# The first token tiles of a macaron block on eight cores: one load queue for two tiles, the LayerNorm weight inside the first, and a new order of statistics and low parts

## The chip, the cores and the metric

One Trainium2 chip, all 8 cores, each with its own program instance and no talk between them. The metric is device microseconds of the slowest core. Kernels are compared by the median over runs: 298.73 us for the kernel before (three runs, 298.31 to 298.83 us).

## The reference

A block of three residual steps on `x` of shape (2, 512, 512), fp32: half a feed-forward, attention, half a feed-forward.

```
x = x + 0.5 * ffn(layernorm(x));  x = x + attn(layernorm(x));  x = x + 0.5 * ffn(layernorm(x))
layernorm(x) = (x - mean) / sqrt(var + 1e-5)
ffn(x):  nx = x * rsqrt(mean(x^2) + 1e-5) * ln_w          # ln_w: 512 values
         (silu(nx @ gate.T) * (nx @ up.T)) @ down.T       # inner size 1792
attn(x): qkv = x @ w_qkv; 32 query heads on 8 key heads of 128, causal, bias -slope * sqrt(distance); softmax; @ w_o
```

## The kernel before

Each core has one batch of 512 tokens in four tiles of 128 rows, its own tokens first, and computes the first feed-forward for all 512. All matmuls keep fp32 accuracy by splitting each operand in a rounded high part (`..._hi`, type fp32r) and the rest (`..._lo`), and summing three products: high by high, low by high, high by low. Weights come as panels of 128 x 1024 floats (512 KB) over SyncE's queue (SP) into a ring of five buffers `raw`; one engine rounds a panel to its high part, another subtracts to get the low part, and the ring buffer is free again after that. `STREAM` is the order of panels; the first are gate and up of chunk 0 (`gu` 0), `gu` 1, `gu` 2 and `d` 0.

Everything is written by hand: each engine has one list of instructions, in order, and waits on semaphores. This case is about the first 21 us, the start of the first feed-forward:

- SP (lines 365 to 374) issues loads: token tile 0, the gate half and the up half of panel 0, token tile 2, panel `gu` 1, token tile 3, then further panels. The load of stream number 6 waits also for `second_low`.
- ScalarE (ACT, lines 561 to 585) issues the loads of token tile 1 and of the LayerNorm weight `lnw_col` from its own queue, loads its table, and waits for the weight. Then it copies the transposed tiles 0 and 1 from PSUM, scaled by the weight (`n_high`, line 493: four pieces of 128 x 128 each tile), rounds the two halves of `gu` 1 (lines 571, 572), makes the statistics of tile 3 (lines 574 to 581), and does `n_high` of tiles 2 and 3.
- VectorE (DVE, lines 790 to 817) makes the statistics of tiles 0 and 1 (lines 672, 676), normalises tile 0 (line 683), rounds the gate half of panel 0 (line 798), normalises tile 1, rounds the up half (line 801), makes the low parts of tiles 0 and 1 (line 694), the statistics of tile 2, the low part of `gu` 1's up half (line 810), and normalises tiles 2 and 3.
- GpSimd (POOL, lines 403 to 429) computes 1/sqrt of each tile's variance (`rstd_of`: lines 388 and 391; lines 424 and 427 for tile 3), the low parts of panel 0's two halves, each as soon as its rounding is there (line 415), and the low part of `gu` 1's gate half (line 419), which comes ahead of tile 2's 1/sqrt.
- TensorE (PE, lines 1142 to 1181) runs `WARM_UP` matmuls on zeros (line 1139; 16, 2 and 2 of them) around the transposes of tiles 0 and 1 (line 946), and then, for "early" tokens (tiles 0 and 1), chunk 0 (lines 980, 990) and chunk 1 (lines 985, 980, 990), with the transposes of tiles 2 and 3 in between; then the "late" tokens, and from there on the regular loop over chunks, whose matmuls stand on lines 923 to 925.

The part of TensorE's list up to the late tokens:

```python
pe.wait_ge(first_high, 2)
both(0, gu_hi, n_hi, early, ...)      # waits for tile 1's high rows, k by k
both(0, gu_hi, n_lo, early, ...)
pe.wait_ge(first_low, 1);  high_low(0, 0, early);  ready(("gu", 0));  high_low(0, 1, early)
pe.wait_ge(second_high, 1);  high_high(1, 0, early)
pe.wait_ge(high_done, 1);  high_high(1, 1, early);  both(1, gu_hi, n_lo, early)
turn(2);  pe.wait_ge(second_low, 1);  high_low(1, 0, early)
turn(3);  ready(("gu", 1));  high_low(1, 1, early)
```

Of the kernel before, what the change touches and what calls it, by code (L numbers as in the profile page):

```python
# [7 lines left out]
F32 = mybir.dt.float32  # L8
# [9 lines left out]
P = 128  # L18
# [22 lines left out]
WARM_UP = (16, 2, 2)  # L41
# [55 lines left out]
def low_count(panel):  # L97

    mine = panel in LOW_ON_DVE
    return sum((p in LOW_ON_DVE) == mine for p in STREAM[:NUMBER[panel] + 1])  # L100
# [13 lines left out]
def macaron_program(nc, x_in, w_gu, w_d, ln_w, w_k, w_v, w_q, w_o, dist_in, out):  # L114
    ctx = ExitStack()
    with ctx:
# [21 lines left out]
        lnw_col = place("lnw_col", [P, KT], F32)  # L138
# [10 lines left out]
        row_total = place("row_total", [P, 2], F32)  # L149
        x_own = place("x_own", [P, D], F32)  # L150
# [111 lines left out]
        def vector_stats(idx):  # L262

            return idx + (idx < QT - 1)

        lnw_in, dist_in_sem, out_written = (sem(n) for n in ("lnw_in", "dist_in", "out_written"))
        ident_filled, ident_made, gate_in = (sem(n) for n in ("ident_filled", "ident_made", "gate_in"))
        second_high, second_low = sem("second_high"), sem("second_low")
        tile3_summed, tile3_mean, tile3_squared = (sem(n) for n in ("tile3_summed", "tile3_mean", "tile3_squared"))
# [68 lines left out]
        def _(sp):  # L338
# [16 lines left out]
            def load(panel):  # L355
# [4 lines left out]
                if w == RING + 1:  # L360
                    sp.wait_ge(second_low, 1)
# [6 lines left out]
            sp.dma_start(x_tile(2), x_rows[:, 2, :]).then_inc(x_in_sem[2], 16)  # L368
            load(STREAM[1])
            sp.dma_start(x_tile(3), x_rows[:, 3, :]).then_inc(x_in_sem[3], 16)  # L370
# [12 lines left out]
        def _(pool):  # L383
# [34 lines left out]
            pool.wait_ge(second_high, 1)  # L418
            pool.tensor_tensor(gu_lo[0][:, 1, 0, :, :], raw[1][:, 0:D], f(gu_hi[0][:, 1, 0, :, :]),
                               ALU.subtract).then_inc(second_low, 1)  # L420
            rstd_of(2, 1)

            pool.wait_ge(tile3_squared, 1)
            pool.tensor_scalar(spread[:, 3:4], moments[:, 3, 1:2], (1.0 + EPS) / D, EPS * EPS, ALU.mult,
                               ALU.add).then_inc(spread_done, 1)
            pool.wait_ge(spread_done, 4)
# [494 lines left out]
        def _(pe):  # L921
# [391 lines left out]
            down2(NPAIR - 1)  # L1313


_INS = ["x", "w_gu", "w_d", "ln_w", "w_k", "w_v", "w_q", "w_o", "dist"]


def core_tokens(share):
# [56 lines left out]
```

## Time and profile before

| | us |
|---|---|
| median of three runs | 298.73 |
| the profiled execution | 298.41 |
| its span, slowest core (core 0) | 296.6 |
| spans of the eight cores | 295.6 to 296.6 |
| PE busy, core 0 | 291.5 (98%) |
| POOL, ACT, DVE busy, core 0 | 158.7, 163.0, 140.5 |

The span runs from a core's first instruction to its last; the time of a run has 1.8 us around it (298.41 less 296.6). TensorE is busy nearly all the time. What isn't matmul of the computation lies at the two ends: some 9 to 11 us at the start, in which PE runs matmuls on zeros and waits, and about 2.6 us after the last matmul.

### The profile page before, as it was taken

Reading aid. Unit: us, or ns where it says so; the run is one execution under the profiler, and the core shown is the slowest. Engines: PE = TensorE matmul, PEld = TensorE weight load, DVE = VectorE, ACT = ScalarE, POOL = GpSimd, SP = SyncE. Lnnn points to the kernel's source line nnn. Section 1 sums busy time; section 2 is a strip of 40 time slices with the busy share of each in tenths; the row PEclk is TensorE's granted clock in tenths of the full one; section 3 lists DMA queues with packets and bytes.
Section 4 is the critical chain, followed back from the end, with each engine's and each line's share of the span. In section 5 each row is a group of like instructions: output and inputs, shape, how many; then the busy total and the mean of one; then the engine's idle time right before and its main releaser. Section 6 shows DMA issues by size and latency. Waiting matters only on the chain.

```text
span 296.6 us, 4116 instructions; the slowest of 8 cores (295.6 to 296.6 us)
## 1 busy us (share of the span) xinstructions
PE 291.5 (98%) x1548; PEld 249.4 (84%) x1548; DVE 140.5 (47%) x283; ACT 163.0 (55%) x321; POOL 158.7 (54%) x89
## 2 busy tenths in 40 slices
PE   8999999999999999999999999999999999999996
PEld 8888888888888888878888888898989898878875
DVE  4775311101111113683456636664565758366663
ACT  2666242233535443245695777747865858686551
POOL 3645715266785852236098097725955174479400
PEclk9999999999999999999999999999999999999999
DMA  6955614233364644003146338460767246257911
GB/s 178 314 183 172 189 65 139 75 98 124 135 197 101 201 141 141 2 0 87 56 129 175 123 105 243 150 212 24 223 180 206 79 147 207 73 152 239 260 59 35
DMA packets 12259, 41.68 MB, mean 141 GB/s; under 512 B 1488, under 2 KB 1744, under 8 KB 12240
## 3 DMA queue, kind: packets, MB, share of 16 engines
q1 hardware_dynamic: 11952, 41.16, 45.5%
q8 instruction: 12, 0.20, 0.3%
q10 hardware_dynamic: 288, 0.26, 0.3%
q14 instruction: 7, 0.06, 0.1%
HBM read 41.16 MB, written 0.26 MB: 140 GB/s over the span
## 4 chain that ended last, share of the span: by engine, by line
PE 87%; DMA 6%; POOL 4%; ACT 1%; DVE 1%; SPq 1%; issue 0%; ACTq 0%
PE bank L923 22%; PE bank L924 22%; PE bank L925 22%; POOL gu_lo L401 3%; DMA raw<-w_gu_dram 3%; PE bank L1092 3%; PE bank L1127 3%; DMA raw<-w_d_dram 2%; PE bank L1128 2%; PE bank L1132 2%; PE bank L1107 1%; PE bank L1115 1%; PE bank L1051 1%; PE bank L946 1%; PE bank L980 1%; PE bank L1109 1%
## 5 line engine op out<-in xcount | busy, mean ns | idle before, releaser
L401 POOL TENSOR_TENSOR gu_lo<-raw,gu_hi 128x1024 fp32r<-128x1024 f32 x18 | 46.1, 2565 | 43.6 <-ACT gu_hi L484 43.6
L401 POOL TENSOR_TENSOR wq_lo<-raw,wq_hi 128x1024 fp32r<-128x1024 f32 x16 | 38.4, 2421 | 37.0 <-ACT wq_hi L484 37.0
L716 DVE TENSOR_TENSOR hf<-bank,silu 128x512 f32<-128x512 f32 x14 | 9.7, 690 | 65.6 <-ACT silu L504 65.6
L923 PE MATMUL bank<-n_hi,gu_hi 128*128 128x512 f32 (+1 forms) x104 | 39.6, 381 | 0.0
L924 PE MATMUL bank<-n_lo,gu_hi 128*128 128x512 f32 (+1 forms) x104 | 39.6, 381 | 0.0
L925 PE MATMUL bank<-n_hi,gu_lo 128*128 128x512 f32 (+1 forms) x104 | 39.6, 381 | 0.0
L504 ACT ACTIVATE silu<-bank 128x512 f32<-128x512 f32 x14 | 8.4, 597 | 47.7 <-PE bank L925 46.9
L923 PE MATMUL bank<-d_hi,h_hi 128*128 128x512 f32 (+1 forms) x72 | 28.3, 393 | 0.0
L925 PE MATMUL bank<-d_hi,h_lo 128*128 128x512 f32 (+1 forms) x72 | 27.7, 384 | 0.0
L924 PE MATMUL bank<-d_lo,h_hi 128*128 128x512 f32 (+1 forms) x72 | 27.6, 384 | 0.0
L484 ACT CAST gu_hi<-raw 128x1024 fp32r<-128x1024 f32 x22 | 22.8, 1051 | 3.6 <-DMA raw<-w_gu_dram 3.6
L925 PEld LDWEIGHTS bank<-n_hi,gu_lo 128*128 128x128 f32 x104 | 19.6, 188 | 3.8
L923 PEld LDWEIGHTS bank<-n_hi,gu_hi 128*128 128x128 f32 x104 | 19.6, 188 | 3.7
L924 PEld LDWEIGHTS bank<-n_lo,gu_hi 128*128 128x128 f32 x104 | 19.6, 188 | 3.6
L541 ACT ACTIVATE scores<-scores,neg_max 128x512 f32<-128x512 f32 (+3 forms) x32 | 17.8, 559 | 6.7 <-DVE neg_max L758 6.7
L758 DVE CUSTOM_DVE_ANT_0 scores<-bank,dist 128x512 f32<-128x512 f32 (+3 forms) x32 | 14.4, 486 | 12.4 <-PE bank L925 12.4
L775 DVE TENSOR_TENSOR pt_lo<-bank,pt_hi 128x512 fp32r<-128x512 f32 (+2 forms) x24 | 13.2, 554 | 13.5 <-ACT pt_hi L550 13.3
L770 DVE TENSOR_SCALAR scores<-scores,row_inv 128x512 f32<-128x512 f32 (+3 forms) x32 | 19.3, 661 | 0.4
L923 PE MATMUL bank<-wv_hi,n_hi 128*128 128x256 f32 x64 | 18.1, 284 | 0.0
L924 PE MATMUL bank<-wv_lo,n_hi 128*128 128x256 f32 x64 | 18.1, 283 | 0.0
L925 PE MATMUL bank<-wv_hi,n_lo 128*128 128x256 f32 x64 | 18.1, 283 | 0.0
L401 POOL TENSOR_TENSOR wo_lo<-raw,wo_hi 128x1024 fp32r<-128x1024 f32 x7 | 16.9, 2412 | 0.0
(187 smaller groups left out, 745.8 us busy)
## 6 DMA issues: line engine op xcount, KB each, us to landing
raw<-w_gu_dram SPq DMA_DIRECT2D x23, 512.0 KB, 4.3
raw<-w_q_dram SPq DMA_DIRECT2D x16, 512.0 KB, 4.4
raw<-w_o_dram SPq DMA_DIRECT2D x16, 512.0 KB, 4.6
raw<-w_d_dram SPq DMA_DIRECT2D x12, 512.0 KB, 5.1
raw<-w_k_dram SPq DMA_DIRECT2D x4, 512.0 KB, 4.5
raw<-w_v_dram SPq DMA_DIRECT2D x4, 512.0 KB, 3.7
raw<-w_gu_dram SPq DMA_DIRECT2D x2, 256.0 KB, 5.1
x_others<-x_dram SPq DMA_DIRECT2D x2, 256.0 KB, 7.8
```

The lines of the kernel that those rows point to most:

```text
L401: pool.tensor_tensor(lo, raw[w % RING][:, :], f(hi), ALU.subtract).then_inc(low_pool_done, 1)
L484: act.copy(panel_parts(panel)[0], raw[w % RING][:, :]).then_inc(high_done, 1)
L541: act.activation(s, s, ACT.Exp, bias=neg_max[:, g % 2, t:t + 1], scale=-1.0, accum_out=row_sum[:, g % 2, t:t + 1]).then_inc(exp_done, 1)
L716: dve.tensor_tensor(hf[c % 2][:, :], ffn_u[c % 2][:, :], silu[c % 2][:, :], ALU.mult).then_inc(h_done, 1)
L758: dve.tensor_tensor_reduce(scores[g % 2][:, SCORE_AT[t]:SCORE_AT[t + 1]], s_bank[u % 2][:, 0:w], dist[:, SEQ - w:SEQ], SCALE * 2.0 ** -g, ...
L770: dve.tensor_scalar(s, s, row_inv[:, g % 2, t:t + 1], None, ALU.mult).then_inc(probs_ready, 1)
L775: dve.tensor_tensor(pt_lo[g % 2][:, part], pt_bank[(3 * g + n) % 2][:, 0:PT_AT[n + 1] - PT_AT[n]], f(pt_hi[g % 2][:, part]), ALU.subtract) ...
L923: pe.matmul(dst, w_hi, m_hi, start=first, stop=False)
L924: pe.matmul(dst, w_hi, m_lo, start=False, stop=False)
L925: return pe.matmul(dst, w_lo, m_hi, start=False, stop=last)
L1092: ins = pe.transpose(dst[:, at * P:(at + 1) * P], scores[g % 2][:, SCORE_AT[t] + j * P:SCORE_AT[t] + (j + 1) * P], ident[:, :])
L1127: pe.matmul(y_bank[:, :], flat(o_hi[g % 2], h), w_hi[:, h, :], start=False, stop=False, skip_group_check=True)
```

## The change

- Token tile 1 is loaded by SP behind tile 0, not by ACT. The LayerNorm weight is appended to the rows of `x` on the host (516 floats a row), so it comes with tile 0 into a tile `x_and_lnw`, and ACT issues no load. The other tiles are read as the first 512 floats of such rows.
- VectorE normalises tiles 0 and 1 one after the other, and then rounds gate half and up half. GpSimd's two low parts of panel 0 wait for both roundings.
- The statistics of tile 3 move from ACT to VectorE, directly behind those of tile 2, ahead of the normalisation of tile 2. GpSimd's 1/sqrt of tile 3 is like that of the others.
- The low part of `gu` 1's gate half moves from GpSimd to VectorE, between the normalisations of tiles 2 and 3; the up half's comes behind the normalisation of tile 3. The load of stream number 6 thus waits for the second of them.
- 13 matmuls on zeros instead of 16 ahead of the first transposes.

```diff
-WARM_UP = (16, 2, 2)
+WARM_UP = (13, 2, 2)
...
-            sp.dma_start(x_tile(0), x_rows[:, 0, :]).then_inc(x_in_sem[0], 16)
+            sp.dma_start(x_and_lnw[:, :], x_rows[:, 0, :]).then_inc(x_in_sem[0], 16)
+            sp.dma_start(x_tile(1), x_rows[:, 1, 0:D]).then_inc(x_in_sem[1], 16)
             sp.dma_start(raw[0][:, 0:D], w_gu[0][:, 0:D]).then_inc(gate_in, 16)
...
             pool.wait_ge(xn_done, 2)
+            pool.wait_ge(first_high, 2)
             for m in range(2):
-                pool.wait_ge(first_high, m + 1)
                 ins = pool.tensor_tensor(gu_lo[0][:, 0, m, :, :], ...)
-            pool.wait_ge(second_high, 1)
-            pool.tensor_tensor(gu_lo[0][:, 1, 0, :, :], ...).then_inc(second_low, 1)
             rstd_of(2, 1)
-            pool.wait_ge(tile3_squared, 1)
-            ...
+            rstd_of(3, 1)
...
-            act.dma_start(x_tile(1), x_rows[:, 1, :]).then_inc(x_in_sem[1], 16)
-            act.dma_start(lnw_col[:, :], ln_w).then_inc(lnw_in, 16)
...
-            act.wait_ge(lnw_in, 16)
+            act.wait_ge(x_in_sem[0], 16)
             n_high(0)
             n_high(1)
...
-            act.wait_ge(x_in_sem[3], 16)
-            act.activation(xc[0][:, :], x_tile(3), ACT.Copy, accum_out=row_total[:, 0:1])...
-            ... (four instructions: sum, two scalings, sum of squares)
             n_high(2)
...
-            normalise(0)
+            for a in range(2):
+                normalise(a)
             dve.wait_ge(gate_in, 16)
             dve.tensor_copy(gu_hi[0][:, 0, 0, :, :], raw[0][:, 0:D]).then_inc(first_high, 1)
-            normalise(1)
             dve.wait_ge(raw_in[0], 16)
             dve.tensor_copy(gu_hi[0][:, 0, 1, :, :], raw[0][:, D:PANEL]).then_inc(first_high, 1)
-            dve.wait_ge(lnw_in, 16)
             n_low(0)
             n_low(1)
-            dve.wait_ge(x_in_sem[2], 16)
-            stats(2)
-            aggregate(2)
+            for a in range(2, QT):
+                dve.wait_ge(x_in_sem[a], 16)
+                stats(a)
+                aggregate(a)
+            normalise(2)
+            dve.wait_ge(second_high, 1)
+            dve.tensor_tensor(gu_lo[0][:, 1, 0, :, :], raw[1][:, 0:D], ...).then_inc(low_dve_done, 1)
+            normalise(3)
             dve.wait_ge(high_done, 1)
             dve.tensor_tensor(gu_lo[0][:, 1, 1, :, :], raw[1][:, D:PANEL], ...).then_inc(low_dve_done, 1)
-            normalise(2)
-            dve.wait_ge(x_in_sem[3], 16)
-            normalise(3)
             n_low(2)
...
-            pe.wait_ge(second_low, 1)
+            pe.wait_ge(low_dve_done, 1)
             high_low(1, 0, early)
```

## Rows read from the trace of the kernel before

**Rows 1.** Spans and granted clock of the cores; three of eight.
```profile
core 0: 296.6 us, clock 0.999
...
core 3: 296.5 us, clock 1.000
core 4: 296.5 us, clock 1.000
```

**Rows 2.** Stretch 20.7 to 270 us, core 0: length, busy us by engine, clock, DMA.
```profile
20.70:270.00 249.30, 249.26 (x1310) 212.80 (x1309) 112.99 (x233) 140.65 (x275) 141.93 (x69) 1.00 0.43 132
```

**Rows 3.** Timeline, core 3: start us, length us, engine, line, operation, tiles, count.
```profile
1.11 5.91 PE L1139 MATMUL bank<-q_first 128*128 128x128 f32 x32 [1.11 <-DVE q_first L790]
...
5.94 0.69 DVE L672 BATCH_NORM_STATS2 stat<-x_own 128x6 f32<-128x512 f32 x1 [4.89 <-DMA x_own<-x_dram]
...
7.90 0.55 DVE L683 TENSOR_SCALAR xn<-x_own,moments,rstd 128x512 f32<-128x512 f32 x1 [0.26 <-POOL rstd L391]
...
8.59 0.63 PE L946 MATMUL bank<-ident,xn 128*128 128x128 f32 x4 [1.58 <-DVE xn L683]
8.89 0.55 DVE L683 TENSOR_SCALAR xn<-x_others,moments,rstd 128x512 f32<-128x512 f32 x1
...
9.33 2.17 ACT L493 ACTIVATE n_hi<-bank,lnw_col 128x128 fp32r<-128x128 f32 x8 [6.12 <-PE bank L946]
9.36 0.42 DVE L801 CAST gu_hi<-raw 128x512 fp32r<-128x512 f32 x1
...
10.87 1.19 PE L980 MATMUL bank<-n_hi,gu_hi 128*128 128x256 f32 x8 [0.27 <-ACT n_hi L493]
...
21.35 0.28 PE L923 MATMUL bank<-n_hi,gu_hi 128*128 128x256 f32 x1
```

**Rows 4.** Timeline, core 4, the same columns.
```profile
11.92 0.62 ACT L571 CAST gu_hi<-raw 128x512 fp32r<-128x512 f32 x1 [1.79 <-DMA raw<-w_gu_dram]
...
12.62 1.30 POOL L419 TENSOR_TENSOR gu_lo<-raw,gu_hi 128x512 fp32r<-128x512 f32 x1 [1.35 <-ACT gu_hi L571]
...
14.01 0.51 POOL L388 TENSOR_SCALAR spread<-moments 128x1 f32<-128x1 f32 x1
...
16.84 0.66 PE L946 MATMUL bank<-ident,xn 128*128 128x128 f32 x4
...
21.19 0.28 PE L923 MATMUL bank<-n_hi,gu_hi 128*128 128x256 f32 x1
```

**Rows 5.** Timeline, core 0, the same columns.
```profile
7.67 1.27 POOL L415 TENSOR_TENSOR gu_lo<-raw,gu_hi 128x512 fp32r<-128x512 f32 x1 [0.66 <-DVE xn L683]
...
7.82 1.40 DVE L801 CAST gu_hi<-raw 128x512 fp32r<-128x512 f32 x1 [0.23 <-DMA raw<-w_gu_dram]
...
12.77 1.37 DVE L810 TENSOR_TENSOR gu_lo<-raw,gu_hi 128x512 fp32r<-128x512 f32 x1 [0.67 <-ACT gu_hi L572]
...
20.86 0.28 PE L923 MATMUL bank<-n_hi,gu_hi 128*128 128x256 f32 x1
...
24.13 0.69 DVE L718 TENSOR_TENSOR h_lo<-hf,h_hi 128x512 fp32r<-128x512 f32 x1 [0.69 <-ACT h_hi L506]
```

**Rows 6.** DMA issues up to 2.1 us, core 3: count, KB each, median us to landing.
```profile
raw<-w_gu_dram SPq DMA_DIRECT2D x2, 256.0 KB, 6.5
x_own<-x_dram SPq DMA_DIRECT2D x1, 256.0 KB, 5.1
x_others<-x_dram ACTq DMA_DIRECT2D x1, 256.0 KB, 5.3
lnw_col<-ln_w_dram ACTq DMA_DIRECT2D x1, 2.0 KB, 6.6
```

**Rows 7.** The same for tile 0 in core 0.
```profile
x_own<-x_dram SPq DMA_DIRECT2D x1, 256.0 KB, 3.3
```

**Rows 8.** DMA issue of tile 3 (at 3.11 us), core 4, the same columns.
```profile
x_others<-x_dram SPq DMA_DIRECT2D x1, 256.0 KB, 9.5
```

**Rows 9.** Chain of waits, core 0, near the end: start us, length us, what.
```profile
274.45 7.38 DMA raw<-w_d_dram
```

More of the change, by code:

```diff
@@ L99, in low_count @@
     mine = panel in LOW_ON_DVE
-    return sum((p in LOW_ON_DVE) == mine for p in STREAM[:NUMBER[panel] + 1])
+    return sum((p in LOW_ON_DVE) == mine for p in STREAM[:NUMBER[panel] + 1]) + (mine and NUMBER[panel] >= NUMBER["gu", 1])
 def job_list():
@@ L111, with macaron_program @@
 JOB, JOBS = job_list()
-def macaron_program(nc, x_in, w_gu, w_d, ln_w, w_k, w_v, w_q, w_o, dist_in, out):
+def macaron_program(nc, x_in, w_gu, w_d, w_k, w_v, w_q, w_o, dist_in, out):
     ctx = ExitStack()
@@ L148, in macaron_program @@
         table_warm = place("table_warm", [P, 4], F32)
-        row_total = place("row_total", [P, 2], F32)
-        x_own = place("x_own", [P, D], F32)
+        x_and_lnw = place("x_and_lnw", [P, D + KT], F32)
+        x_own, lnw_col = x_and_lnw[:, 0:D], x_and_lnw[:, D:D + KT]
         n_at = cursor[0]
@@ L262, in vector_stats @@
         def vector_stats(idx):
-            return idx + (idx < QT - 1)
-        lnw_in, dist_in_sem, out_written = (sem(n) for n in ("lnw_in", "dist_in", "out_written"))
+            return idx + 1
+        dist_in_sem, out_written = (sem(n) for n in ("dist_in", "out_written"))
         ident_filled, ident_made, gate_in = (sem(n) for n in ("ident_filled", "ident_made", "gate_in"))
-        second_high, second_low = sem("second_high"), sem("second_low")
-        tile3_summed, tile3_mean, tile3_squared = (sem(n) for n in ("tile3_summed", "tile3_mean", "tile3_squared"))
+        second_high = sem("second_high")
         x_in_sem = [sem(f"x_in{a}") for a in range(QT)]
@@ L972, in gate_or_up, with both @@
                 return ins
-            def both(c, weights, rows, tokens, rows_in=None, first=False):
+            def both(c, weights, rows, tokens, rows_in=None, first=False, last=(False, False)):
                 for k in range(KT):
@@ L980, in both @@
                         pe.matmul((ffn_g, ffn_u)[m][c][:, tokens], weights[0][:, c, m, k, :], rows[:, k, tokens],
-                                  start=first and k == 0, stop=False)
+                                  start=first and k == 0, stop=last[m] and k == KT - 1)
             def high_high(c, m, tokens):
@@ L986, in high_high, with high_low @@
                               stop=False)
-            def high_low(c, m, tokens):
+            def high_low(c, m, tokens, last=True):
                 for k in range(KT):
                     ins = pe.matmul((ffn_g, ffn_u)[m][c][:, tokens], gu_lo[0][:, c, m, k, :], n_hi[:, k, tokens],
-                                    start=False, stop=k == KT - 1)
+                                    start=False, stop=last and k == KT - 1)
                 return ins
@@ L1345 @@
     w_d = np.ascontiguousarray(down.T.reshape(NPAIR, 2, P, D).transpose(0, 2, 1, 3)).reshape(NPAIR, P, PANEL)
-    ln_w = np.ascontiguousarray(np.asarray(L0_ffn_ln_w).reshape(KT, P).T)
+    ln_w = np.tile(np.asarray(L0_ffn_ln_w).reshape(KT, P).T, (QT, 1))
     qkv = np.asarray(L0_attn_w_qkv)
@@ L1356 @@
     w_o = np.ascontiguousarray(wo).reshape(2 * NG, P, PANEL)
-    shared = {"w_gu": w_gu, "w_d": w_d, "ln_w": ln_w, "w_k": w_k, "w_v": w_v, "w_q": w_q, "w_o": w_o}
+    shared = {"w_gu": w_gu, "w_d": w_d, "w_k": w_k, "w_v": w_v, "w_q": w_q, "w_o": w_o}
     order = [core_tokens(j) for j in range(SHARES)]
@@ L1362 @@
         b, j = divmod(core, SHARES)
-        arrays = dict(shared, x=np.ascontiguousarray(x[b][order[j]]), dist=tables[j])
+        arrays = dict(shared, x=np.concatenate([x[b][order[j]], ln_w], axis=1), dist=tables[j])
         maps.append({f"{n}_dram": arrays[n] for n in _INS})
```

24 lines of the change are left out of this document (5 added, 19 removed).

## The prediction

> **What bounds the kernel now.** I read the page first: TensorE is busy 98% of the span. Then the spans of the cores, to see who sets the time: cores 0, 3 and 4 are level within 0.1 us [rows 1], at full clock. Then the regular stretch: from 20.7 to 270 us PE is busy 249.26 of 249.30 us [rows 2], so nothing can be won there and nothing that is late there shows. The reader is to see that the first matmul of line 923 is a milestone: it starts at 20.86, 21.35 and 21.19 us in cores 0, 3 and 4 [rows 3 to 5], and the span less this is 275.7, 275.15 and 275.3 us. Two cores that start the regular loop 0.16 us apart end 0.1 us apart. Core 0 loses some 0.5 us more, late: its chain of waits has a panel that took 7.38 us from issue to landing at 274 us [rows 9]. So the sum is: milestone of each core, plus 275.2 (core 0: 275.7), and the largest counts.
>
> What sets the milestone differs by core. In core 3 it is the arrival of the tokens: tile 0 lands at 5.9 us (0.79 + 5.1) [rows 6], its statistics begin at 5.94, normalising at 7.90, the transpose at 8.59, ACT's high rows at 9.33 and the first real matmul at 10.87 [rows 3]; from there PE has work without a break, 10.48 us of it, up to 21.35. In core 4 it is panel `gu` 1: it lands just ahead of 11.92, ACT rounds its gate half, GpSimd subtracts from 12.62 for 1.30 us, and only then does tile 2's 1/sqrt begin (14.01), which leads to the transpose of tile 3 at 16.84; the milestone is 4.35 us behind that [rows 4].
>
> **The change part by part.**
>
> **Loads.** The same bytes are ahead of every transfer as before; what changes is their order. Before, tiles 0 and 1 shared the DMA engines and landed 0.2 us apart, at 5.9 and 6.1 us in core 3 [rows 6]. Now tile 0 goes alone. For it I bound the landing by 4.1 us, which core 0 has even when shared (0.79 + 3.3) [rows 7], and 5.9, unchanged; I take some 4.5, since core 3's late landing is that of two tiles together. Tile 1 is issued one slot of SP later and can't land before the bytes of both are in: I take the 6.1 of before, with 4.3 and 7.3 as ends (a tile that lands right behind core 0's tile 0; and one that shares the fate of the third transfer, the gate half, part of the pair whose median landing is 6.5 us after issue in the same rows). The weight's own landing at 7.8 us (1.23 + 6.6) [rows 6] lay ahead of ACT's start at 9.33 and cost core 3 nothing; its cover would be gone now, but it comes with tile 0.
>
> **From tokens to the first matmul.** From the start of a tile's statistics to its normalising are 1.96 us (5.94 to 7.90), normalising takes 0.55, the transpose starts 0.14 later and ACT 0.74 behind that [rows 3]. Tile 1 is no longer queued behind tile 0's statistics or the gate half's rounding: statistics at 6.12, normalised 8.08 to 8.63, transpose 8.77, high rows from 9.51, the first piece 0.27 us later (2.17 for eight), and 0.26 until PE starts: 10.04 us. PE's other conditions: the two roundings, which now stand behind the normalisation, 8.63 + 2 x 0.42 [rows 3] = 9.47 us, so the cover of the gate half's rounding is gone but in core 3 nothing follows from it; and the pace of ACT from the transpose of tile 0, 2.28 us (8.59 to 10.87), with tile 0 at 4.5 + 2.67 = 7.2 us: 9.5 us. So core 3's first real matmul is at 10.04 instead of 10.87, 0.83 us earlier, its milestone 20.5, its span 295.7 us.
>
> **Fewer matmuls on zeros.** They take 5.91 us for 32 records in core 3 [rows 3] (0.18 a record in the mean), so six records fewer end about 0.6 to 1.1 us sooner. They hold up the transpose only where tile 0 is early. Their cost can be on the other side: see the rivals.
>
> **GpSimd behind both roundings.** In core 0 the rounding of the up half took 1.40 us, beside GpSimd's subtraction that began 0.15 us before it [rows 5]; in core 3, where VectorE was first, 0.42 us [rows 3]. The new wait takes this 1 us out of core 0's chain. Behind the wait stand GpSimd's two low parts, 2.6 us from the second rounding: ready at 9.47 + 2.7 = 12.2 us in core 3. PE wants the second 2.9 us into its own list, at 12.9. Hidden, with 0.7 us to spare, less in cores where the roundings come last.
>
> **Tile 2, tile 3 and the low parts of `gu` 1.** For core 4 the chain over GpSimd's 1.30 us goes. What is late next is tile 3: VectorE now can't normalise tile 2 before tile 3 is in, at 12.6 us (3.11 + 9.5) [rows 8]. Then statistics and aggregation, 0.9 (0.69 and 0.18), until 13.5; normalise tile 2, 0.55, 14.05; low part of the gate half 0.69 to 1.37 us, by the same operation with VectorE alone and beside GpSimd [rows 5]: 14.75 to 15.4; normalise tile 3: 15.3 to 16.0. Transpose of tile 3 at 15.4 to 16.1 instead of 16.84 [rows 4]: 0.7 to 1.4 us earlier, the milestone 19.8 to 20.4, the span 295.1 to 295.7. I take the lower half of the low part's price, 20.1, since GpSimd has only the small 1/sqrt of tile 3 then. Core 0's chain is of this kind, and a gain of 0.8 to 1.4 gives 19.5 to 20.1 + 275.7 = 295.2 to 295.8. ACT drops its statistics of tile 3 and has nothing to do in that time; the panel with stream number 6 is issued behind the second low part, later than before, but is used in the regular loop, where PE waits for nothing.
>
> Here a shared resource speaks against the move. Rows first: GpSimd's tiny operation on 128x1 took 0.51 us at 14.01 [rows 4], beside a VectorE subtraction like the one that took 1.37 [rows 5]. The Trainium skill (SBUF — State Buffer, Who interferes with whom) says that a VectorE instruction with two SBUF inputs and a GpSimd instruction that reads SBUF lock each other out for a whole instruction. The trace agrees. By that rule tile 3's 1/sqrt and the moved low part would queue up, and the sum would be the upper end of the range just given.
>
> **The sum.** The largest of 295.7 (core 3), 295.1 to 295.7 (core 4) and 295.2 to 295.8 (core 0) is about 295.6, against 296.6: 1.0 us less. The profiled execution took 298.41, so it would be 297.4; the median of the runs, 0.3 above it, becomes 298.73 - 1.0 = 297.7 us.
>
> The Trainium skill (DMA: Bandwidth & Descriptors, How a descriptor splits into AXI transactions) says that a row which doesn't start on a multiple of 256 bytes costs one more transaction; rows of 516 floats mostly don't. By it the token loads would be about an eighth longer, an estimate of 0.1 us a tile. No row here shows it.
>
> **The rivals.**
>
> *Tile 1 is late on the shared queue* (ends slower). It is second in line and SP issues it 0.45 us later; if its landing is like the gate half's, 7.6 to 7.8 us in such a core, the first matmul is at 3.94 behind it, 11.6, the milestone 22.1 and the time 299.4. It decides from a landing at 6.9 us on; between 6.6 and 6.9 the gain is under 0.3. For it: stragglers of up to 2 us exist, core 3 against core 0. Against: the bytes ahead of tile 1 are the same. Chance 0.10, and 0.08 for the half way, 298.5.
>
> *The clock rises late.* The granted clock went to its upper level during the matmuls on zeros in every core I looked at; with 13 of them and a pause behind, one core may still be at 1.2 GHz when real work starts. Each us of dense work at the lower level costs half a us; if all of the work of chunk 0 (3.3 us at the upper level) runs at the lower, 3.3 us are lost less the slack: about 300. Chance 0.04.
>
> *The lock takes over.* If the low parts on VectorE take 1.37 both, and tile 3's 1/sqrt waits for the first, tile 3 is normalised 0.7 us later than the upper end: milestone 21.0, time 298.4 to 298.5. Chance 0.10.
>
> *It doesn't do what it says.* What is won at the start is lost again late, as with core 0's slow panel at 274 us, because loads now have less time in which PE covers them. PE would show new idle time past 21 us; time 298.2 to 298.8. Against: rows 2, and cores with different milestones keep their distance. Chance 0.08.
>
> The forecast itself: 0.60.
>
> **How the numbers follow.** A measurement of this kernel can tell about 0.2%, 0.6 us. The forecast runs from 297.1 (tile 1 early in all cores, short low part) to 298.2. With half of the half-way cases inside, the range is 297.0 to 298.7. Faster by over 0.2% is below 298.13: 0.58 from the forecast and 0.06 from the upper edges of the lock and the loss later, 0.64. Slower is above 299.33: 0.10 from tile 1 or the clock. Within 0.2%: 0.26.
>
> **What would show it.** Right: the first matmul on line 980 in the slowest core near 10.0 us and never past 10.4; the rounding of the up half 0.42 us in all cores; line 923 first at 20.5 us or earlier in all; the distance from there to the end unchanged at 275.2. Tile 3's statistics wait for its landing, and the low part of the gate half is at 0.7 to 1.2 us. Wrong: tile 1 landing later than 6.6 us in any core; the records of matmuls on zeros at the slow pace to their end; idle time of PE between the transposes of tiles 2 and 3; new waits of PE past 21 us.

## The result, and the profile after

Ten runs of each gave medians of 297.48 us (after) and 298.78 us (before): 1.30 us less. Two runs of each were in a slower state, with a die at a lower clock; all ratios leave such runs out, and here the ratio is 0.9955, with a 95% interval of 0.9937 to 0.9974. The profiled execution of the changed kernel took 297.92 us.

Spans of the cores, three of eight (the others 294.4 to 294.8), against [rows 1]:

```profile
core 0: 294.3 us, clock 1.000
...
core 2: 295.2 us, clock 1.000
...
core 7: 296.1 us, clock 1.000
```

The order of the cores is another: 0, 3 and 4, level at 296.5 before, are now at 294.3 to 294.6, and core 7 stands 0.9 us above the next. The regular stretch of core 7, and below it the 26 us behind it; the columns are those of [rows 2]:

```profile
20.40:270.00 249.60, 249.51 (x1311) 213.03 (x1311) 107.16 (x233) 141.71 (x275) 142.70 (x69) 1.00 0.42 133
270.00:296.00 26.00, 23.14 (x112) 18.66 (x110) 14.28 (x21) 11.01 (x19) 6.74 (x3) 1.00 0.48 140
```

PE has no more idle time in the regular stretch than before. So everything was won ahead of the milestone, which is now the first matmul of line 903. The timeline of core 7, the slowest, answers to [rows 3] and [rows 5]; the columns are the same:

```profile
1.10 5.92 PE L1119 MATMUL bank<-q_first 128*128 128x128 f32 x26 [1.10 <-DVE q_first L769]
...
3.64 0.69 DVE L651 BATCH_NORM_STATS2 stat<-x_and_lnw 128x6 f32<-128x512 f32 x1 [2.59 <-DMA x_and_lnw<-x_dram]
...
4.83 0.69 DVE L651 BATCH_NORM_STATS2 stat<-x_others 128x6 f32<-128x512 f32 x1 [0.28 <-DMA x_others<-x_dram]
...
6.81 0.66 PE L926 MATMUL bank<-ident,xn 128*128 128x128 f32 x4
...
7.35 0.42 DVE L778 CAST gu_hi<-raw 128x512 fp32r<-128x512 f32 x1
...
9.24 0.43 DVE L780 CAST gu_hi<-raw 128x512 fp32r<-128x512 f32 x1 [1.47 <-DMA raw<-w_gu_dram]
...
9.72 1.21 PE L960 MATMUL bank<-n_hi,gu_hi 128*128 128x256 f32 x8 [0.93 <-DVE gu_hi L780]
...
20.33 0.28 PE L903 MATMUL bank<-n_hi,gu_hi 128*128 128x256 f32 x1
```

Tile 0 is in at 3.6 us and tile 1 at 4.8, where core 3 had 5.9 and 6.1 before. Neither sets the first real matmul here. VectorE has rounded the gate half at 7.77 and waits 1.47 us for the *up half* of panel 0, rounds it in 0.43 us, and PE, idle for 0.93 us, starts at 9.72. DMA issues of this core up to 2.1 us (against [rows 6] and [rows 7]):

```profile
x_and_lnw<-x_dram SPq DMA_DIRECT2D x1, 258.0 KB, 2.8
x_others<-x_dram SPq DMA_DIRECT2D x1, 256.0 KB, 3.6
raw<-w_gu_dram SPq DMA_DIRECT2D x1, 256.0 KB, 4.5
```

The chain of waits of core 7 begins with the fourth transfer, and near its end is the counterpart of [rows 9] (start us, length us, what):

```profile
2.16 7.06 DMA raw<-w_gu_dram
...
264.67 9.13 POOL gu_lo L398 x3
273.82 7.45 DMA raw<-w_d_dram
```

From 20.33 to the end core 7 takes 275.74 us, while the other seven take 275.1 to 275.3. The half microsecond that core 0 lost late has moved to core 7, with a panel of the same kind: issued at 273.82, it took 7.45 us, and PE then paused 0.34 us at 284.11.

The chain that answers to [rows 4], in core 7, where panel `gu` 1 (12.03) and tile 3 (12.70) both come last of all cores:

```profile
12.05 0.62 ACT L558 CAST gu_hi<-raw 128x512 fp32r<-128x512 f32 x1 [2.30 <-DMA raw<-w_gu_dram]
...
13.72 0.41 POOL L385 TENSOR_SCALAR spread<-moments 128x1 f32<-128x1 f32 x1 [0.26 <-DVE moments L655]
...
14.00 0.68 DVE L789 TENSOR_TENSOR gu_lo<-raw,gu_hi 128x512 fp32r<-128x512 f32 x1
...
14.22 0.88 POOL L388 TENSOR_TENSOR rstd<-spread,half_power 128x1 f32<-128x1 f32 x1
...
15.13 0.55 DVE L662 TENSOR_SCALAR xn<-x_others,moments,rstd 128x512 f32<-128x512 f32 x1 [0.45 <-POOL rstd L388]
...
15.92 0.60 PE L926 MATMUL bank<-ident,xn 128*128 128x128 f32 x4
```

The lock that the prediction weighed is there: GpSimd's operations on 128x1 take 0.41 and 0.88 us beside VectorE's subtraction, against 0.19 and 0.55 elsewhere in this core, and VectorE, through with the subtraction at 14.68, waits 0.45 us until it can normalise tile 3. PE doesn't notice: its row at 15.92 has no idle time ahead of it.

Three numbers of each core tell the rest. The first real matmul is at 8.59 to 9.72 us (before: 9.30 to 10.87), the milestone at 19.05 to 20.33 (20.36 to 21.35), and between the two lie 10.38 to 10.82 us (10.48 to 11.5; PE stood idle 0.40 to 0.76 us ahead of tile 2's transpose in cores 0, 2 and 4). Two things thus changed: the tokens' chain is shorter, and the pause ahead of tile 2's transpose is gone.

The three cores that set the time before gained far more than the kernel: their spans fell by 2.3, 2.1 and 1.9 us (cores 0, 3 and 4). Core 7, at 295.7 us before, was not among them; its milestone moved from 20.51 to 20.33 only, its span is 0.4 us longer, and it sets the time of this execution.

### The profile page after: what moved, and what is told of

The parts are those of the page before. It is cut to its first block, busy times and chain, and to the rows that moved or that the text cites. A ratio compares the mean times of both kernels' runs of the same rounds, so it can differ in the third digit from the quotient of the medians.

```text
span 296.1 us, 4097 instructions; the slowest of 8 cores (294.3 to 296.1 us)
## 1 busy us (share of the span) xinstructions
PE 290.9 (98%) x1542; PEld 249.2 (84%) x1542; DVE 133.8 (45%) x286; ACT 161.6 (55%) x315; POOL 158.0 (53%) x88
## 4 chain that ended last, share of the span: by engine, by line
PE 88%; DMA 5%; POOL 3%; DVE 1%; ACT 1%; SPq 0%; issue 0%; ACTq 0%
PE bank L903 22%; PE bank L905 22%; PE bank L904 22%; POOL gu_lo L398 3%; PE bank L1072 3%; PE bank L1107 3%; DMA raw<-w_d_dram 3%; PE bank L1112 2%; PE bank L1108 2%; DMA raw<-w_gu_dram 2%; PE bank L960 2%; PE bank L1087 1%; PE bank L1095 1%; PE bank L1031 1%; PE bank L970 1%; PE bank L926 1%
## 5 line engine op out<-in xcount | busy, mean ns | idle before, releaser
L905 PEld LDWEIGHTS bank<-n_hi,gu_lo 128*128 128x128 f32 x104 | 19.6, 188 | 3.8
L904 PEld LDWEIGHTS bank<-n_lo,gu_hi 128*128 128x128 f32 x104 | 19.6, 188 | 3.7
L903 PEld LDWEIGHTS bank<-n_hi,gu_hi 128*128 128x128 f32 x104 | 19.6, 188 | 3.7
L473 ACT CAST wq_hi<-raw 128x1024 fp32r<-128x1024 f32 x16 | 16.3, 1071 | 0.0
```

What stands on the lines that cost most here:

```text
L473: act.copy(panel_parts(panel)[0], raw[w % RING][:, :]).then_inc(high_done, 1)
L903: pe.matmul(dst, w_hi, m_hi, start=first, stop=False)
L904: pe.matmul(dst, w_hi, m_lo, start=False, stop=False)
L905: return pe.matmul(dst, w_lo, m_hi, start=False, stop=last)
```

## The experiments

Ratios are to runs of the kernel before on the same chip (its medians there were 298.45, 298.97, 298.98 and 298.80 us), with 95% intervals. The first four kernels share one chip, the next four another, then three, then one. Compare across chips by the ratios, and with care: of these chips the changed kernel itself ran on the first only, so what a chip does to the ratio isn't known, and a difference of 0.1 or 0.2% between two groups isn't shown to come from the kernel.

**The changed kernel once more**, as the base of the next three.

> The changed kernel once more, unaltered, as the control for the others of this call. Expected: 297.4 us, 0.44% under the kernel before; milestones (first matmul of the regular loop) of the eight cores between 19.0 and 20.4 us, 275.1 to 275.3 us from there to the end, in one core at times 0.5 us more. The theory of the shared queue (token tiles 0 and 1 in order) says that tile 0 lands by 4.2 us and tile 1 by 5.3 us in every core.

Measured: 297.30 us, 0.9950 (0.9938 to 0.9962). Milestones 18.91 to 19.75 in the profile; the longest core's span is 295.26 us in the mean of the runs, against 296.77 for the kernel before. The result repeats.

**The loads as before** (the rest as changed, 13 matmuls on zeros).

```diff
+            act.dma_start(x_tile(1), x_rows[:, 1, 0:D]).then_inc(x_in_sem[1], 16)
+            act.dma_start(lnw_col, x_rows[:, 0, D:]).then_inc(lnw_in, 16)
...
-            act.wait_ge(x_in_sem[0], 16)
+            act.wait_ge(lnw_in, 16)
             n_high(0)
...
-            sp.dma_start(x_tile(1), x_rows[:, 1, 0:D]).then_inc(x_in_sem[1], 16)
```

> The changed kernel with the old loads: tile 1 and the LayerNorm weight come over ACT's queue, beside tile 0 on SP's. All else is as changed. Theory 1 (the tokens in order carry the early part of the gain): tiles 0 and 1 land together again, at 3.9 to 6.1 us, so the first real matmul is at 9.3 to 10.9 us, its slowest core about 1 us later than changed; 298.2 to 298.5 us, the mean core 0.5 us longer. Rival (the order of VectorE's and GpSimd's work carries all of it; the loads are only moved bytes): 297.4 us, as changed.

Measured: 299.40 us, 1.0032 (1.0018 to 1.0046): slower than before. Cores and clock in the profile:

```profile
core 0: 296.8 us, clock 0.994
...
core 3: 299.4 us, clock 0.987
core 4: 296.9 us, clock 0.994
...
core 6: 297.2 us, clock 0.994
```

Core 3 of that kernel, first its PE rows, then three stretches with the granted clock as third figure from the end:

```profile
9.85 1.09 PE L928 MATMUL bank<-ident,xn 128*128 128x128 f32 x4 [3.63 <-DVE xn L663]
...
13.14 2.05 PE L962 MATMUL bank<-n_hi,gu_hi 128*128 128x256 f32 x8
...
15.00 1.30 PE L962 MATMUL bank<-n_lo,gu_hi 128*128 128x256 f32 x8
```

```profile
6.30:8.90 2.60, 0.00 (x0) 0.00 (x0) 1.64 (x4) 0.00 (x0) 0.54 (x2) 0.94 1.01 312
9.00:15.40 6.40, 5.55 (x26) 5.58 (x27) 4.83 (x15) 3.30 (x10) 3.47 (x6) 0.50 1.02 336
15.50:24.30 8.80, 8.70 (x71) 8.41 (x71) 5.47 (x15) 4.05 (x10) 2.89 (x5) 1.00 0.42 140
```

This is the rival "the clock rises late", with a turn that I had not thought of: the clock had risen by 5.3 us. It *fell back* to 1.2 GHz at 8.60, while PE stood idle for 3.63 us behind the last matmul on zeros, since tile 0 landed only at 7.2, and it came back at 15.43. Eight matmuls on line 962 take 2.05 us at the lower level, and 1.19 at the upper in the kernel with 16 matmuls on zeros below; the row at 15.00 lies across the rise. In cores 0, 4 and 6 the clock fell behind pauses of 1.9 to 2.2 us (at 8.35, 8.95 and 8.71, just after PE had gone on to the transposes); behind pauses of 1.44 and 1.66 us, in cores 2 and 5, it stayed. Over all runs 20 of 96 core spans had a mean clock under 0.998, in 11 of the 12 runs, and none of 216 in the kernel before on this chip; on the other three chips the kernel before shows it too, in 11 of 640. The Trainium skill (TensorE: Matmul & The Clock Gate, The HAM clock gate) says that the throttled state is the default and that activity releases it; the trace agrees: in core 3 the clock fell with PE idle and rose again at 15.43 with PE at work.

**The late part as before**: tile 3's statistics on ACT, the low part of `gu` 1's gate half on GpSimd.

```diff
+            pool.tensor_tensor(gu_lo[0][:, 1, 0, :, :], raw[1][:, 0:D], ...).then_inc(second_low, 1)
             rstd_of(2, 1)
-            rstd_of(3, 1)
+            pool.wait_ge(tile3_squared, 1)
...
+            act.activation(xc[0][:, :], x_tile(3), ACT.Copy, accum_out=row_total[:, 0:1])...
```

> The changed kernel with the later part as before: statistics of tile 3 on ACT, the low part of panel gu 1's gate half on GpSimd ahead of tile 2's 1/sqrt. Loads, first roundings and warm-up are as changed. Theory 1 (two chains of equal length, tokens and panel gu 1; both must be shortened): the milestone is the landing of gu 1 plus 9.3 us, and with landings of 10.1 to 12.0 us the slowest core is at 21.2 us: about 298.3 us, nearly nothing gained in the slowest core, though the mean core gains 0.6 us. Rival (the tokens alone set the end): 297.4 us.

Measured: 298.00 us, 0.9979 (0.9962 to 0.9997). The pauses are back in six of eight cores, 0.26 to 0.98 us. Core 6:

```profile
11.65 0.62 ACT L570 CAST gu_hi<-raw 128x512 fp32r<-128x512 f32 x1 [2.33 <-DMA raw<-w_gu_dram]
...
12.35 1.30 POOL L420 TENSOR_TENSOR gu_lo<-raw,gu_hi 128x512 fp32r<-128x512 f32 x1 [0.21 <-ACT gu_hi L570]
...
14.91 0.55 DVE L682 TENSOR_SCALAR xn<-x_others,moments,rstd 128x512 f32<-128x512 f32 x1 [0.72 <-POOL rstd L392]
...
15.52 0.66 PE L944 MATMUL bank<-ident,xn 128*128 128x128 f32 x4 [0.57 <-DVE xn L682]
```

Tile 2's transpose stands 3.9 us behind `gu` 1's landing. This chain doesn't depend on the tokens of chunk 0; making those earlier only makes the pause longer.

**GpSimd behind each rounding, as before.**

```diff
-            pool.wait_ge(first_high, 2)
             for m in range(2):
+                pool.wait_ge(first_high, m + 1)
```

> The changed kernel with GpSimd's two low parts of panel 0 each behind its own rounding again. Theory (the two engines lock each other out): where GpSimd has begun on the gate half when the up half lands, VectorE's rounding of the up half takes 0.8 to 1.4 us instead of 0.43; the first real matmul moves up to 0.8 us later in those cores, none where the up half lands after GpSimd is through (9.1 us). Mean core 0.3 us longer, time 297.4 to 297.7 us. Rival (the wait is of no use since the landing of the up half hides it): 297.4 us and no rounding over 0.5 us.

Measured: 297.75 us, 0.9990 (0.9969 to 1.0011). Most of this loss is not the rounding: in 4 of the 12 runs one core had a mean clock of 0.994, and these took 298.86 to 300.31 us. The other eight took 297.59 us in the mean, beside 297.21 for the changed kernel on the same chip, so the rounding is worth some 0.4 us. Core 2:

```profile
7.85 1.27 POOL L412 TENSOR_TENSOR gu_lo<-raw,gu_hi 128x512 fp32r<-128x512 f32 x1 [1.06 <-DVE gu_hi L778]
8.10 1.30 DVE L780 CAST gu_hi<-raw 128x512 fp32r<-128x512 f32 x1 [0.39 <-DMA raw<-w_gu_dram]
...
9.45 1.22 PE L960 MATMUL bank<-n_hi,gu_hi 128*128 128x256 f32 x8 [0.93 <-DVE gu_hi L780]
```

The rounding takes 1.30 and 1.24 us in two cores and 0.70 in a third, always where GpSimd has begun first, and 0.42 in the others. The up half lands at 7.5 to 8.4, just when GpSimd would start, so which core is hit is a matter of 0.2 us. As the loads stand now this rounding is what the first real matmul waits for in such a core, and the wait is worth more than before.

**The loads as before, with 16 matmuls on zeros**, to take the clock out of it.

```diff
-WARM_UP = (13, 2, 2)
+WARM_UP = (16, 2, 2)
```

> The changed kernel with the old loads (tile 1 and weight on ACT's queue) and 16 matmuls on zeros instead of 13. With 13 of them and the old loads, four of eight cores paused 1.8 to 3.6 us ahead of the first transpose, fell to the lower level of the clock at 8.3 to 8.9 us and ran the start of the feed-forward at it, and the kernel took 299.4 us. Theory 1 (the short warm-up is only safe with early tokens; the old loads by themselves cost about 0.8 us): with 16 the clock stays up in all cores, 298.1 to 298.4 us. Rival (the old loads themselves put the clock at risk, whatever the warm-up): 299 us or more, and cores with a mean clock under 0.998.

Measured: 1.0022 (1.0005 to 1.0039). In the profile no clock fell, though core 4 paused for 2.10 us; in four other runs of this kernel one core's did (4 of 88 core spans, beside 4 of 272 in the kernel before).

```profile
1.11 5.25 PE L1121 MATMUL bank<-q_first 128*128 128x128 f32 x32 [1.11 <-DVE q_first L770]
8.46 0.63 PE L928 MATMUL bank<-ident,xn 128*128 128x128 f32 x4 [2.10 <-DVE xn L663]
```

Tile 0 landed at 4.3 to 6.1 and tile 1 at 5.0 to 6.3, the first real matmul was at 9.23 to 11.07, and the milestone 10.48 behind it in seven of eight cores. The seven runs in which no core's clock fell took 298.85 us in the mean, beside 298.92 for such runs of the kernel before. So the falls of the clock make this kernel slower than the one before; without them it is level with it, and with the loads as before nothing of the change is left as a gain.

**The changed kernel with 16 matmuls on zeros.**

> The changed kernel with 16 matmuls on zeros instead of 13. Theory 1: they last to 6.6 to 7.7 us, up to 8.1 us where the clock is late, and tile 0, normalised at 6.3 to 6.8 us, waits for them; ACT's eight high rows then set the first real matmul, 2.28 us behind the first transpose: 9.0 to 9.9 us instead of 8.3 to 9.7 us. Mean core 0.4 us longer, 297.5 to 297.8 us. Rival (the landing of the up half hides it): 297.3 us, mean core as changed.

Measured: 0.9971 (0.9959 to 0.9983). I had costed the shorter warm-up at nothing. By the ratios it is worth something like 0.2% (0.9950 and 0.9955 with 13), but the intervals touch and the chips differ, so the size isn't shown; the rows show only that the matmuls on zeros are now in the way. Core 2:

```profile
1.11 6.57 PE L1119 MATMUL bank<-q_first 128*128 128x128 f32 x32 [1.11 <-DVE q_first L769]
7.51 0.60 PE L926 MATMUL bank<-ident,xn 128*128 128x128 f32 x4
```

The matmuls on zeros end at 6.49 to 7.67 us and the first transpose is at 6.33 to 7.51, in all cores with no idle time ahead: where tile 0 is early, they hold it up. In the changed kernel they end at 6.09 to 7.02.

**The new loads alone, on the kernel before.**

> The kernel before with the new loads alone (tile 1 behind tile 0 on SP's queue, weight in tile 0's rows). Theory 1 (two chains): tiles 0 and 1 land by 4.2 and 5.5 us, the first real matmul is at 9.0 to 9.9 us; but the milestone is bound by the landing of panel gu 1 plus 9.3 us, so the slowest core is at 21.0 us or later: 298.1 to 298.4 us, 0.0 to 0.1% under the kernel before, mean core 0.3 to 0.5 us shorter. Rival (the loads carry the whole gain): 297.4 us.

Measured: 0.9982 (0.9968 to 0.9996). First real matmuls at 9.36 to 10.14 and milestones at 19.75 to 21.01; core 4 shows what takes the place of the tokens:

```profile
11.75 0.62 ACT L570 CAST gu_hi<-raw 128x512 fp32r<-128x512 f32 x1 [1.73 <-DMA raw<-w_gu_dram]
...
15.61 0.66 PE L944 MATMUL bank<-ident,xn 128*128 128x128 f32 x4 [0.90 <-DVE xn L682]
```

Loads alone give 0.2%, all without the loads gives nothing, both give 0.5%.

**An attempt to go further: the gate half's products first**, so that PE doesn't wait for the up half, with n's low part of tile 0 ahead of the up half's rounding.

```diff
             dve.tensor_copy(gu_hi[0][:, 0, 0, :, :], raw[0][:, 0:D]).then_inc(first_high, 1)
+            n_low(0)
...
+            for k in range(KT):
+                rows_ready(n_hi_done, 1, k)
+                pe.matmul(ffn_g[0][:, early], gu_hi[0][:, 0, 0, k, :], n_hi[:, k, early], ...)
-            both(0, gu_hi, n_hi, early, ...)
+            high_high(0, 1, early)
```

> The changed kernel, made to start on the gate half alone: TensorE does the four gate products of chunk 0 before it waits for the rounded up half, and VectorE makes the low rows of tile 0 ahead of rounding the up half. In the changed kernel the last thing to arrive in the slowest core was the up half (landing at 9.2 us, first real matmul at 9.72 us). Theory 1 (the landing of the up half is the bound now): first real matmul at 8.6 to 9.1 us, 0.1 to 0.8 us won per core, 296.9 to 297.1 us. Rival (the chain of tile 3's landing, statistics and low parts is late next): the pause moves to the transposes of tiles 2 and 3, 297.3 us.

Measured: 0.9991 (0.9978 to 1.0004). The first product is at 8.53 to 9.14, as wanted, but a new wait stands in every core. Core 7:

```profile
9.80 0.42 DVE L781 CAST gu_hi<-raw 128x512 fp32r<-128x512 f32 x1
...
10.36 2.54 POOL L412 TENSOR_TENSOR gu_lo<-raw,gu_hi 128x512 fp32r<-128x512 f32 x2 [3.25 <-DVE gu_hi L781]
...
12.96 0.74 PE L970 MATMUL bank<-n_hi,gu_lo 128*128 128x256 f32 x4 [0.51 <-POOL gu_lo L412]
```

The up half had landed at 8.78; VectorE was busy with `n_lo` and rounded it a microsecond late, and GpSimd's two low parts behind both roundings were then late for PE. The milestones are at 20.16 to 20.78, and cores 3 and 7, the longest, lose another microsecond late (276.3 and 276.2 us from the milestone to the end).

**The same with GpSimd behind each rounding and tile 0's transposes in a second bank**, so that neither stands in the way.

```diff
-            if idx == 1:
-                return [(bank[1], slice(0, 2)), (bank[7], slice(2, KT))]
+            if idx < 2:
+                return [(bank[idx], slice(0, 2)), (bank[(5, 7)[idx]], slice(2, KT))]
```

> The changed kernel, made to start on the gate half alone, mended: besides the four gate products ahead of the rest on TensorE and the low rows of tile 0 ahead of rounding the up half, the transposed tile 0 lies in two PSUM banks, so its low rows can begin after two high pieces, and GpSimd makes the gate half's low part while VectorE makes low rows (which read only one operand from SBUF). Without these two, TensorE waited 0.5 us for GpSimd's second low part in every core and the kernel took 298.7 us. Theory 1 (with the waits gone, the landing of the up half is hidden up to 9.1 us): first product at 8.6 to 9.1 us, milestones 19.1 to 19.9 us, 296.9 to 297.2 us. Rival (VectorE's list is the bound: rounding the up half at 9.1 us is later than its landing in most cores): 297.5 us or more.

Measured: 0.9968 (0.9952 to 0.9985). The wait for GpSimd is gone and the first product is at 8.29 to 9.04, but tile 3's transpose now comes late by up to 0.26 us, and the milestones, 19.30 to 19.89 (19.6 in the mean of the cores), are not earlier than those of the changed kernel (19.5 and 19.4 in its two profiles). Not shown to be better.

**Rows of 576 floats** (2304 bytes, a multiple of 256; 60 of them padding), for the rule on descriptors that the prediction cited.

```diff
-        ... x=np.concatenate([x[b][order[j]], ln_w], axis=1)
+        ... x=np.concatenate([x[b][order[j]], ln_w, np.zeros((SEQ, ROW - D - KT), np.float32)], axis=1)
```

> The changed kernel with rows of 576 floats (2304 bytes, a multiple of 256) in memory instead of 516; the same 516 or 512 floats of each are loaded. In two runs with tile 1 on ACT's queue and rows of 516 floats, tile 0 landed at 4.5 to 7.4 us, against 3.9 to 5.9 us in the kernel before with rows of 512. Theory 1 (a row that doesn't start on a multiple of 256 bytes costs nothing that counts): tile 0 lands at 3.6 to 4.1 and tile 1 at 4.3 to 5.5 us, 297.3 us. Rival (such rows make token loads slower): tile 1 lands 0.2 to 0.5 us earlier in the mean of the cores, 297.0 us.

Measured: 0.9976 (0.9962 to 0.9990). Tile 0 landed at 3.39 to 4.30 (3.8 in the mean of the cores; 3.6 in the changed kernel's second profile). By the prediction's estimate it should have been some 0.1 us earlier; the measurement shows no such gain. The ratio is above the changed kernel's 0.9950, on another chip; whether the padding has a part in that isn't separated. The longest span, 295.8 us, is core 7's, which lost a microsecond late (276.2 from its milestone to the end). The slowest milestone, 20.50 in core 2, had another cause, `gu` 1 landing at 12.43:

```profile
13.12 1.26 PE L966 MATMUL bank<-n_hi,gu_hi 128*128 128x256 f32 x8 [0.79 <-ACT gu_hi L559]
```

**The loads wholly as before**, rows of 512 floats and the weight as a tensor of its own, with 16 matmuls on zeros and the rest as changed.

> The changed kernel with the loads fully as before: tile 1 and weight on ACT's queue, rows of 512 floats, the weight as an array of its own, and 16 matmuls on zeros. The same with rows of 516 floats took 298.99 us beside 298.97 for the kernel before. Theory 1 (with the old loads, the tokens' chain sets the end whatever follows, and rows don't matter): 298.4 to 299.0 us, within 0.1% of the kernel before, first real matmul at 9.3 to 11 us. Rival (the rows of 516 floats made the tokens late): 297.9 to 298.2 us and tile 0 at 3.9 to 5.9 us.

Measured: 299.72 us, 1.0032 (1.0008 to 1.0055). So it isn't the long rows that make the kernels with two queues slow. Issues of core 5, the slowest, and then its timeline:

```profile
raw<-w_gu_dram SPq DMA_DIRECT2D x2, 256.0 KB, 8.1
x_others<-x_dram ACTq DMA_DIRECT2D x1, 256.0 KB, 4.6
x_and_lnw<-x_dram SPq DMA_DIRECT2D x1, 256.0 KB, 3.9
x_and_lnw<-ln_w_dram ACTq DMA_DIRECT2D x1, 2.0 KB, 8.1
```

```profile
9.36 2.18 ACT L481 ACTIVATE n_hi<-bank,x_and_lnw 128x128 fp32r<-128x128 f32 x8 [6.15 <-DMA x_and_lnw<-ln_w_dram]
...
10.90 1.19 PE L962 MATMUL bank<-n_hi,gu_hi 128*128 128x256 f32 x8 [1.50 <-ACT n_hi L481]
```

Both halves of panel 0 landed past 9.1 there, 8 us after issue, and the last to come was the LayerNorm weight, 2 KB on ACT's queue, at 9.3. Tile 0 was transposed from 7.43 on, but ACT could scale it only from 9.36. The up half was rounded at 10.33, and PE started 0.57 us later, at 10.90, when ACT's pieces were there. In the kernel with the old loads and 16 matmuls on zeros, ACT is late in the same way in cores 0 and 5 (from 9.29 and 9.52), and there PE starts 0.5 and 0.6 us behind the rounding. So the weight in tile 0's rows, to which the prediction gave no price, is a part of what the new loads give.

In 7 of 96 core spans, in 6 of the 12 runs, the clock was under 0.998 (5 of 232 in the kernel before). The other six runs took 299.06 us in the mean, beside 298.85 for such runs of the kernel before, a difference within the scatter.

**Half of the late part undone**: `gu` 1's gate low part on GpSimd again, tile 3's statistics left on VectorE.

```diff
+            pool.wait_ge(second_high, 1)
+            pool.tensor_tensor(gu_lo[0][:, 1, 0, :, :], raw[1][:, 0:D], ...).then_inc(second_low, 1)
             rstd_of(2, 1)
             rstd_of(3, 1)
...
-            dve.wait_ge(second_high, 1)
-            dve.tensor_tensor(gu_lo[0][:, 1, 0, :, :], raw[1][:, 0:D], ...).then_inc(low_dve_done, 1)
```

> Half of what the earlier run with the late part as before undid: the low part of gu 1's gate half is again GpSimd's, ahead of the 1/sqrt of tile 2, and PE waits for it; tile 3's statistics stay on VectorE. Two questions. First, which half of the late part carries its gain. GpSimd's subtraction takes 1.30 us from about 0.7 us behind gu 1's landing, and the 1/sqrt of tile 2 (some 0.8 us) stands behind it, so tile 2 is normalised 2.9 us behind that landing and its transpose stands 3.6 behind it, against 3.89 in the run with both undone (11.63 to 15.52 in its core 6), where GpSimd's small operation had a VectorE subtraction beside it. If the low part carries the gain, PE pauses of 0.2 to 0.6 us stand ahead of tile 2's transpose in the cores where gu 1 lands last, and the ratio to the kernel before is about 0.998, as with both undone (0.9979); if the statistics carry it, there are no such pauses and the ratio is about 0.995. Second, the time outside the span: time less the longest core's span was 1.79 us in the kernel before on one chip and 1.77 on two others, 1.73 and 1.75 in the two kernels with the late part as before, and 1.93 to 1.96 in all with the new late part and new loads. If the low part's engine decides that, it is about 1.75 here; if the statistics (four ScalarE operations fewer) do, 1.95.

Measured: 0.9985 (0.9968 to 1.0001). Core 4:

```profile
12.47 1.29 POOL L418 TENSOR_TENSOR gu_lo<-raw,gu_hi 128x512 fp32r<-128x512 f32 x1 [0.99 <-ACT gu_hi L563]
...
15.31 0.66 PE L928 MATMUL bank<-ident,xn 128*128 128x128 f32 x4 [0.64 <-DVE xn L667]
```

The pauses ahead of tile 2's transpose are back in three cores (0.16 to 0.64 us). In the mean of the runs the longest core's span is 0.7 us under the kernel before on this chip (296.43 against 297.10); on the first chip it was 0.3 us under with both halves undone and 1.5 with neither. So the low part's engine carries most of the late part's gain, as far as two chips compare. Whether the place of tile 3's statistics adds to it isn't shown: the intervals of the two kernels, 0.9968 to 1.0001 and 0.9962 to 0.9997, nearly coincide. And the time outside the span (time less the longest span, the same runs) went up to 2.01 us. That figure follows the kernel with little scatter:

```
kernel                                        outside the span, us (mean, standard error)
before, on four chips                         1.77 to 1.79 (0.01)
late part as before / new loads alone         1.73 / 1.75  (0.01)
changed, and 16 zeros, 576 floats,
  each rounding, gate first (twice)           1.93 to 1.96 (0.03)
low part alone undone                         2.01         (0.02)
loads as before, 13 / 16 / rows of 512        2.09 / 2.10 / 2.10 (0.01)
```

It is low in the kernels in which ACT has tile 3's statistics, and high where VectorE has them, whichever engine makes the low part. The mechanism lies outside the trace and stays open.

## Why the prediction was right, and where it missed

1. *The bound and the milestone.* Held. From the milestone to the end it is 275.1 to 275.3 us in seven cores, and everything was won ahead of it.
2. *The landings.* Mis-sized, both of them. Tile 0 was taken at 4.5 with 4.1 as the lower bound; it lands at 3.59 to 4.14. Tile 1 was taken at 6.1, the landing it had when two tiles shared the engines; it lands at 4.25 to 5.19, near the lower bound of 4.3. I had treated the pair's joint landing as the time that the bytes need. More likely it was the time that they need with the gate half and the up half in flight beside them, and one queue keeps these behind; that is an argument, as no run varies the number of transfers in flight alone. In return the up half is later (up to 9.22 us; 8.71 before). The weight in tile 0's rows had no term in the sum; the two kernels with the old loads and 16 matmuls on zeros show that a late weight costs 0.5 to 0.6 us where it comes last (three of 16 core spans in their profiles).
3. *Core 3's first real matmul at 10.04.* It is at 8.80. Tile 1 no longer sets it; the pace of ACT from the transpose of tile 0 does (6.52 in core 3, and 2.28 us on: a condition that the prediction listed and took for slack). In the slowest core the up half sets it, at 9.72. That the slowest core is near 10.0 and never past 10.4 was right in size by luck: it named the wrong transfer, and the wrong core.
4. *Fewer matmuls on zeros, costless.* The end moved by 0.5 to 0.7 us, the lower end of the 0.6 to 1.1 expected; that it is worth nothing except where tile 0 is early missed that tile 0 now *is* early in every core. The ratio without it is 0.9971, on another chip. Its danger is real too, above all with late tokens.
5. *GpSimd behind both roundings.* Right: 0.42 to 0.43 us for the up half's rounding in all cores, no wait of PE for the low parts. The spare time in the slowest core is smaller than the 0.7 us of the prediction: in core 7 the second low part ends at 12.35, and PE comes to it at about 12.6.
6. *Tile 3's chain.* Right in its steps. The transpose of tile 3 in core 4 was forecast for 15.4 to 16.1 and is at 15.04; the milestone for 20.1 and is at 19.44. Tile 3 lands 0.9 us earlier there than the 12.6 that I carried over, and the low part took 0.68 us, the lower price.
7. *The lock* that the Trainium skill describes (SBUF — State Buffer, Who interferes with whom) occurs in seven of the eight cores, GpSimd's two operations at 0.41 to 0.45 and 0.88 us. In core 5 GpSimd's two began first and took 0.19 and 0.60. Where it occurs tile 3 is later by half a microsecond; the rival built on it fell because PE has other work until then.
8. *The rule on descriptors* (the Trainium skill, DMA: Bandwidth & Descriptors, How a descriptor splits into AXI transactions): no gain from aligned rows. Its 0.1 us is below what the scatter of the landings, 0.6 us between cores, could show.
9. *The sum.* 1.0 us was forecast and 1.3 measured, and that they lie so near is in part luck. For cores 0, 3 and 4 the forecast was 0.8 to 1.4 us of span, and they won 1.9 to 2.3, since the tokens came earlier than costed. What kept the kernel from winning as much is core 7, which the prediction left out. By the profiled executions it is 0.5 (298.41 to 297.92), because core 7 has late landings and the late loss at once; in the means of the runs of the repeat the longest span fell by 1.5 us (296.77 to 295.26), of which 0.2 went to the time outside it, which I had taken as fixed at 1.8.

Of the rivals, *tile 1 late on the shared queue* never came near its 6.6 us. *The loss late* is there in one core, with its old size; in two of the variants it grew to a microsecond in a core or two. *The clock* isn't seen in the changed kernel (no core span of 104 under 0.998), but it isn't absent with early tokens: the six other kernels with the new loads and 13 matmuls on zeros show it in 8 of 528 core spans, about as often as the kernel before (11 of 856); with the old loads and 13 it is 20 of 96. One sign that the prediction called wrong was there, and cost nothing: in cores 5 and 7 the matmuls on zeros kept the slow pace to their end, seven records a microsecond from 6 to 7 us as from 2 to 3, against nine or ten between 5 and 6 in cores 1 to 3. When the real work of core 7 began, at 9.72, the clock was up: eight matmuls took 1.21 us.

What stays open: what the time outside the span is, and why the clock falls more often with late tokens. With 16 matmuls on zeros, the old loads and the new rest, runs without a fall have a longest span 0.1 to 0.4 us under that of the kernel before, and lose it again to the 0.3 us more outside the span. Within the new loads, no run separates the order on one queue from the weight in tile 0's rows. And whether VectorE's low part with ACT's statistics would keep the one gain without the other loss wasn't tried.

## What to carry to other kernels

When several small first transfers decide the start, putting them on one queue in the order of use can buy the first ones time at the expense of the last (here 3.6 to 4.1 us for the first, up to 9.2 for the fourth): look at once at who waits for the last, and in every core, as the slowest core after a change can be one that wasn't slow before. A chain that is shortened alone gives little if a second one ends within half a microsecond of it; undo each part singly, since here loads alone gave 0.2%, everything but the loads nothing, and both 0.5%. Before a warm-up on zeros is cut, make sure that the real work comes right behind it in the slowest core. And look at single runs: here one core's clock in a third of the runs made a variant look worse than its own cost.

## What was not expected of the hardware

- The granted clock of a core fell from 2.4 to 1.2 GHz behind a warm-up of 26 records and a pause of 1.9 to 3.6 us, in three of four cores just after PE had gone on, and took until 11.8 to 15.4 us to come back. Behind a warm-up of 32 records a pause of 2.10 us left it up in the profile, though it fell in 4 of 88 core spans of that kernel's runs.
- GpSimd's two operations on 128x1 took 0.41 to 0.45 and 0.88 us where VectorE's subtraction ran beside them, in seven cores, and 0.19 and 0.60 in the one where they began first.
- Four transfers of 256 KB on one queue landed at 3.6, 4.8, 6.2 and 9.2 us in core 7. Spread over two queues with the same bytes, the first two mostly landed 0.2 us apart, at 4.2 to 7.4 us in the two kernels with the long rows, and the weight's 2 KB landed 8.1 us after their issue in core 5 with short rows.
- The time outside the longest core's span is a property of the kernel, 1.73 to 2.10 us, with a standard error of 0.01 to 0.03 us: it took back 0.2 of the 1.5 us won in the span, and no row of the trace shows it.
